# A gated cross-attention layer over 32 batches: the batch loop written out as straight code

**Profiler page.** One profiled execution on the slowest core, in us unless ns is written; L12 is line 12 of the kernel. 1 busy time (PEld: TensorE's weight loads), 2 busy tenths in 40 slices (PEclk: granted clock), 3 DMA queues, 4 the chain that ended last, 5 costly groups with the idle time before them and its releaser, 6 DMA issues.

```text
span 2334.5 us, 73563 instructions
## 1 busy us (share of the span) xinstructions
PE 2226.7 (95%) x23552; PEld 1905.8 (82%) x23552; DVE 1981.8 (85%) x10282; ACT 1670.4 (72%) x5174; POOL 1744.3 (75%) x2642
## 2 busy tenths in 40 slices
PE   6989999999999999999999999999999999999994
PEld 5868888888888888888888888888888888888872
DVE  5997888889888888888889888888888889888883
ACT  4766777777777776777777777776777777777772
POOL 4666778877777877777877777877777777778765
PEclk9999999999999999999999999999999999999996
DMA  4322222232223232223232222222223233222222
GB/s 151 105 87 74 91 93 93 82 101 94 91 92 95 81 100 93 92 92 101 75 101 95 89 92 100 79 97 97 90 91 101 76 99 99 86 92 101 74 82 73
DMA packets 80981, 215.89 MB, mean 92 GB/s; under 512 B 7088, under 2 KB 13872, under 8 KB 80560
## 3 DMA queue, kind: packets, MB, share of 16 engines
q10 hardware_dynamic: 35712, 130.04, 16.8%
q1 hardware_dynamic: 44848, 80.62, 10.2%
HBM read 189.66 MB, written 20.97 MB: 90 GB/s over the span
## 4 chain that ended last, share of the span: by engine, by line
PE 83%; ACT 6%; DVE 4%; issue 3%; POOL 2%; ACTq 0%; DMA 0%; another core or an unknown queue 0%; POOLq 0%; DVEq 0%
PE ps_g L384 32%; PE ps_g L409 14%; PE ps_y L521 14%; PE ps_x L500 6%; PE ps_s L460 6%; PE ps_t L474 4%; PE ps_g L417 3%; PE ps_g L539 3%; ACT prob L659 2%; PE ps_x L481 2%; DVE rest L845 1%; DVE top L837 1%; ACT ffn_in L610 1%; ACT v_half L610 1%; PE ps_s L444 1%
## 5 line engine op out<-in xcount | busy, mean ns | idle before, releaser
L969 POOL TENSOR_SCALAR prob<-prob,row_inv 128x256 f32<-128x256 f32 (+7 forms) x1024 | 432.6, 441 | 502.8 <-DVE row_inv L821 502.8
L837 DVE MAX8 top<-rest 128x8 f32<-128x256 f32 (+6 forms) x2688 | 689.3, 312 | 0.0
L845 DVE MATCH_REPLACE8 rest<-top,rest 128x256 f32<-128x256 f32 (+6 forms) x1792 | 535.1, 310 | 0.0
L659 ACT ACTIVATE prob<-prob,max_bias 128x256 f32<-128x256 f32 (+7 forms) x1024 | 414.3, 414 | 78.7 <-POOL prob L1014 78.6
L1014 POOL TENSOR_TENSOR prob<-scores,prob 128x288 f32<-128x288 f32 (+2 forms) x512 | 431.1, 863 | 3.2 <-ACT prob L648 1.0
L521 PE MATMUL ps_y<-w_out,head_hi 128*128 128x512 f32 x1024 | 391.1, 423 | 38.1 <-issue 26.3
L837 DVE MAX8 top<-scores 128x8 f32<-128x256 f32 (+7 forms) x1024 | 242.2, 298 | 145.9 <-ACT scores L636 140.4
L648 ACT ACTIVATE prob<-scores,thr_bias 128x256 f32<-128x256 f32 (+7 forms) x1024 | 347.3, 433 | 22.9 <-DVE thr_bias L851 22.9
L384 PE MATMUL ps_g<-xt_hi,wq_hi 128*128 128x256 f32 x1024 | 314.0, 307 | 2.7 <-DVE wk_lo L881 2.7
L384 PE MATMUL ps_g<-ct_hi,wk_hi 128*128 128x256 f32 x1024 | 290.6, 284 | 1.4 <-POOL ct_lo L988 1.4
L384 PE MATMUL ps_g<-ct_hi,wk_lo 128*128 128x256 f32 x1024 | 290.6, 284 | 0.0
(11 more groups left out here) (112 smaller groups left out, 5670.4 us busy)
## 6 DMA issues: line engine op xcount, KB each, us to landing
w_out<-w_out_kept ACTq DMA_DIRECT2D x248, 512.0 KB, 3.3
x_in<-in_x SPq DMA_DIRECT2D x32, 512.0 KB, 3.5
x_in<-in_ctx SPq DMA_DIRECT2D x32, 512.0 KB, 4.6
res<-in_x SPq DMA_DIRECT2D x32, 512.0 KB, 3.6
out<-res SPq DMA_DIRECT2D x32, 512.0 KB, 2.8
w_out_kept<-w_out SPq DMA_DIRECT2D x8, 512.0 KB, 3.5
ffn_in<-in_L_xattn_W_proj SPq DMA_DIRECT2D x8, 256.0 KB, 4.1
res<-in_L_xattn_Wq SPq DMA_DIRECT2D x3, 512.0 KB, 5.5
```

The lines of the kernel that those rows point to most:

```text
L659: nc.scalar.activation(at, at, ACT.Exp, bias=max_bias[:, b, n:n + 1], scale=SCALE, accum_out=row_sum[:, b, n:n + 1]).then_inc(exp_done, 1)
L837: found[j] = step(nc.vector.max(top[:, b, n, 8 * r:8 * r + 8], found_in(r, j)))
L845: found[j] = step(nc.vector.match_replace(rest[:, R_AT[j]:R_AT[j] + WIDTH[j]], top[:, b, n, 8 * r:8 * r + 8], found_in(r, j), REMOVED))
L969: return nc.gpsimd.tensor_scalar(out_, in_, a, b, ALU.mult, ALU.mult)
```

**Starting point.**

- median of 3 runs: 2336.14 us (2335.99 to 2336.3)
- profiled execution, its own time: 2336.31 us
- span in the profile: 2334.5 us
- mean granted TensorE clock: 0.984
- busy: TensorE / weight load / VectorE / ScalarE / GpSimd: 95% / 82% / 85% / 72% / 75%
- chain that ended last: TensorE / ScalarE / VectorE / issue / GpSimd: 83% / 6% / 4% / 3% / 2%
- instructions that the profile counts: 73563
- DMA queues of kind "instruction": 421 packets, 5.23 MB

**Reference program.**

```python
def reference(x, ctx_1024, g_xattn, g_ffn, Wq, Wk, Wv, W_proj, b_proj, kernel, s_in, s_k, bias):
    index = _layernorm(x)
    q = jnp.einsum('bte,hed->bhtd', index, Wq)
    k = jnp.einsum('bse,hed->bhsd', ctx_1024, Wk)
    v = jnp.einsum('bse,hed->bhsd', ctx_1024, Wv)
    scores = jnp.einsum('bhtd,bhsd->bhts', q, k) * HEAD ** (-0.5)
    scores = jnp.where(causal, scores, neg_inf)
    thresh = jax.lax.top_k(scores, 25)[0][..., -1:]
    scores = jnp.where(scores >= thresh, scores, neg_inf)
    out = jnp.einsum('bhts,bhsd->bhtd', jax.nn.softmax(scores), v)
    x = x + jnp.tanh(g_xattn[0]) * (out.transpose(0, 2, 1, 3).reshape(b, t, 1024) @ W_proj + b_proj)
    xq = (_layernorm(x).astype(bf16).astype(f32) / s_in).astype(float8_e4m3fn)
    kq = (kernel.astype(f32) / s_k).astype(float8_e4m3fn)
    return x + jnp.tanh(g_ffn[0]) * ((xq @ kq * (s_in * s_k)).astype(bf16) + bias)
```

**Patch.** On every engine the loop is gone: all batches are written out one after the other, each with its own number as a constant. The wait of `before_loop` stays where it was, ahead of batch 2. The order of the work on each engine is the same.

```diff
         def iterations(eng, body, end, before_loop=None):
-            for it in range(PEELED):
-                body(it, it % 2)
-            if before_loop:
-                before_loop()
-            with eng.Fori(PEELED // 2, (BATCH - 2) // 2) as pair:
-                for parity in range(2):
-                    body(2 * pair + parity, parity)
-            for it in range(BATCH - 2, end):
+            for it in range(end):
+                if it == PEELED and before_loop:
+                    before_loop()
                 body(it, it % 2)
```

**Predicted.** The prediction took TensorE, busy for 95% of the span, to bound the kernel. Its terms summed as 2336.1 - 26.3 - 4 = 2305.8 us, predicted as 2306 us with a range of 2299 to 2316 us.

**Effect.** New time over old: 0.9833, so faster.

| | before | after |
|---|---|---|
| median of 4 runs | 2336.06 us (2333.46 to 2336.3) | 2296.06 us (2295.9 to 2297.89) |
| span in the profile | 2334.5 us | 2295.9 us |
| mean granted TensorE clock | 0.984 | 0.986 |
| instructions that the profile counts | 73563 | 69881 |
| DMA queues of kind "instruction" | 421 packets, 5.23 MB | 356 packets, 4.47 MB |

The ratio is 0.9833 (95% interval 0.9816 to 0.985): 40 us faster, where 30 us were forecast. Lines are numbered 5 lower than before: the output projection is L516.

What follows compares the result with a forecast made beforehand.

Steps and rivals of the forecast that it cites:

- the pause ahead of the first projection: TensorE's idle time at L521 with no releaser, 13 times, taken as the loop's jump back; VectorE's 29.2 us lies off the path.
- The first term: At the 13 returns of the loop: TensorE's idle time ahead of the first projection, 26.3 us, comes off the path.
- The second term: Granted clock of 0.79 over 8 us behind three returns: removing the pause gives back at most 5.0 us, counted as 4.
- A TensorE that is already fully busy gains nothing: Constants replace register values in the waits: this saves sequencer instructions, but was claimed to gain a fully busy TensorE nothing.
- The way to end slower: Fetching long straight code pauses the sequencer every batch: 32 pauses of 2.0 us, about 38 us more, near 2374 us; slower: 0.03.

**Why the prediction was right about the returns and too small in its sum.**

**The cause.** The kernel is 40 us faster, mainly because TensorE, which sets the time, no longer jumps back 13 times over some 3,000 instructions. Each return stopped it for 2.14 to 2.65 us, 29.7 us in all; the lower clock behind three of them cost 4.2 us more, and its waits against register values 3.3 us. With TensorE alone in the loop the kernel took 2339.17 us, with TensorE alone in straight code 2295.11 us: taking the loop from the other four alone gains nothing.

**That the pause ahead of the first projection is the return, and that only TensorE's counts: right.** With 6 returns in place of 13 there were 6 pauses and 2316.92 us, with 1 return 2303.93 us. VectorE kept its 13 pauses (24.4 us) in the kernel with TensorE alone straight, at no cost.

**The first term, 26.3 us for the returns: mis-sized, 29.7 us.** It was read from TensorE's idle time, and idle time begins where the profile has the last matmul end. That end is modelled. From one weight load to the next, which are starts, a return took 2.39 us on average where an ordinary step takes 0.11 us: 13 x 2.28 = 29.7 us. At all 13 returns the two differ in the same way: the last matmul's record lasts 0.27 us, though in full flow the next one starts 0.11 us behind its start, and the first matmul behind the pause starts 0.01 us after its weight load in place of 0.11 us. That is 0.26 us a return, 3.4 us in all. The idle time of the weight loads would have been too large, with 46.0 us in 72 waits at L521, since it mixes the returns with other pauses. The Trainium skill, page "Perfetto Trace Analysis", section "Summary: the profiler window per engine type", says that for TensorE the profile reports up to an estimated end and that the actual one is hidden. The 3.4 us agree with it, as far as they come from the record's end (0.16 of 0.26 us a return).

**The second term, 4 us by the granted clock: right.** Behind three of the 13 returns the clock fell from 2.4 to 1.2 GHz for a part of the next 8 us (0.79 on average), and the loads there gained 1.4 to 1.5 us each, 4.4 us in all, or 4.2 us over the loads behind all 13. In the four kernels in which TensorE loops there were 33 returns and 9 such falls between 200 and 2200 us, each within 2 us of a return's end; in the three kernels in which it runs straight code there was none. Why it falls behind some returns and not behind others wasn't settled.

**"A TensorE that is already fully busy gains nothing" from constants in its waits: wrong; a term put at nothing measured 3.3 us.** A TensorE shown busy for 69.82 of 70 us between two returns still had two short waits in each batch, which the records of matmuls in flight cover, for the low part of the heads that GpSimd computes. There TensorE's instructions on registers come on top of the wait: the first weight load began 0.217 and 0.129 us behind GpSimd's end, and 0.054 and 0.053 us with constants. With TensorE alone in the loop they were 0.222 and 0.127 us, and with TensorE alone straight 0.05 us at both, so the registers are its own. A part is lost again in a longer wait for ScalarE. What was left is 0.13 to 0.17 us a batch, 4 us over the 26 batches behind the first return, less 0.9 us near one late transfer: 3.3 us in the two traces. The kernel with a single return agrees: 0.16 us a batch in its second turn, with no jump back in it.

**The rest.** 2.2 us came ahead of the first return, 1.8 of them where the loop is entered. TensorE stopped there for VectorE for 3.83 us before and 3.35 us after, and the granted clock around the stop, from 178 to 192 us, was 0.76 and 0.88. All three traces with every engine in a loop have the longer pair and none of the four others has it, so a part of the gain stands at the entry to the loop, which the prediction left out; its cause was not tested. 0.6 us went the other way behind the loop. With the terms above, 29.7 + 4.2 + 3.3 + 2.2 - 0.6 = 38.8 us, and the spans differ by 38.6 us; the medians differ by 40.0 us, as the profiled run of the kernel after was the longest of its four.

**What failed, taken together.** The forecast was 30.3 us of gain. The returns measured by idle time left out 3.4 us, the waits put at nothing 3.3 us, and the entry to the loop 1.8 us. None of these alone moves 2305.8 us below the range's lower end of 2299 us; together they do.

**The way to end slower, a pause for code at every batch: it did not come.** Between 200 and 2200 us of the straight kernel no gap between two weight loads is above 1.2 us. Straight code of more than 40,000 TensorE instructions arrives in time.

**What a return is made of.** A return over a few instructions, put in at the same 13 places, cost nothing: 2297.25 us, and 0.11 us from load to load. The page "Advanced Engine Details and Errata" of the Trainium skill, section "Control Flow Timing", puts a compare-and-branch at about 108 ns; in these traces one that falls through took 0.08 us, one that jumps back over a few instructions 0.21 to 0.35 us, and one that jumps back over a turn of two batches or more 3.31 to 4.32 us. TensorE's sequencer runs ahead of its weight loads: a branch over a whole turn is recorded 1.4 to 1.5 us ahead of the turn's last weight load. So much of its time is hidden, and a short return is hidden whole. The page "Runtime: NRT & Kernel Launch" of the Trainium skill, section "Instruction fetch mechanics", says that TensorE keeps 2048 instructions, refilled in blocks of 16 KiB, with purely sequential prefetch. The turn here has 2944 matmuls and weight loads, so by that page the target of the jump was no longer held, and the fetch had to start anew. The traces agree: 28 more packets of 16 KB for TensorE's program with 13 returns, and 2.1 to 2.8 us whether a turn had two batches or four (3.1 us in the single return over fourteen). They also show the fetch at each place. In all 33 returns a packet of 16 KB, of the queue whose count follows TensorE's program, starts 0.9 to 1.5 us behind the start of the branch, and the next turn's first weight load comes 1.6 to 1.9 us after that packet has landed; the later it lands, the longer the pause. In the kernel with one return it landed 1.36 us behind the turn's last weight load, the latest of all, and the pause was the longest, 3.13 us. Register arithmetic at the head of a turn is not what fills the pause: its first instruction starts 0.20 to 0.28 us ahead of the first weight load. A long body that still fits wasn't tried, so where the limit lies is open.

**What to carry to other kernels.**

Ask of a loop what its return costs on the engine that sets the time, measured from the start of one instruction to the start of the next, and make that engine's turns longer or its code straight; the others kept their loops here at no cost. A return that led back over thousands of instructions cost over 2 us each time, and now and then a spell of the lower clock; one over a few instructions was hidden. Where the busy engine meets another in a close handover, register arithmetic in its waits showed in the time (0.16 us a batch here), though its busy share was close to full.

**What the runs showed of the hardware that was not expected.**

- Taking the loop from all engines but TensorE made the kernel slower, 2339.17 against 2334.12 us. In both pairs of traces with TensorE's code alike (looped or straight), straight code on the others brought GpSimd's `head_lo` later, and TensorE by 0.08 to 0.11 us a batch at the two places where it waits for it. Which of their instructions does it is open.
- The length of the body hardly mattered to a return between two batches (2.39 us on average) and four (2.46 us); the one return over fourteen took 3.13 us. Only a body of a few instructions made it vanish.
- The record of TensorE's compare-and-branch holds the whole return, 3.4 to 3.9 us in the kernel before, and 1.5 us of it lie under weight loads that were already on their way. The pause in the profile is only what is left.
